# Eight layer normalisations by halves of the rows, and a context turned on TensorE

**Trace summary.** How to read it: one execution, slowest core, us unless ns; L and a number is a source line. 1 busy time by engine, 2 the same in 40 slices (tenths; PEclk the granted TensorE clock), 3 DMA queues, 4 the chain that set the end, 5 groups by cost and what they waited for, 6 DMA issues and landing times.

```text
span 2683.1 us, 40890 instructions
## 1 busy us (share of the span) xinstructions
PE 2441.5 (91%) x13984; PEld 2064.6 (77%) x13984; DVE 1300.1 (48%) x2687; ACT 1251.9 (47%) x3021; POOL 745.6 (28%) x689
## 2 busy tenths in 40 slices
PE   4799999998999879979899999977999999988997
PEld 2688888887888668858688888854888888877886
DVE  4666666665321143354444444455666666664112
ACT  2466666663211124534466666632666666652111
POOL 4444444432200121223311111103444444423002
PEclk7899999997999978979899999988999999997998
DMA  6422222011379630002101101000000100003996
GB/s 183 128 75 74 74 74 74 27 37 37 106 264 323 229 106 1 0 24 78 36 28 32 36 27 41 22 11 14 28 27 28 30 29 31 22 29 115 351 364 217
DMA packets 121211, 230.46 MB, mean 86 GB/s; under 512 B 11018, under 2 KB 62346, under 8 KB 120231
## 3 DMA queue, kind: packets, MB, share of 16 engines
q1 hardware_dynamic: 110084, 193.89, 21.9%
q0 software_dynamic: 11040, 35.40, 4.1%
HBM read 199.37 MB, written 47.19 MB: 92 GB/s over the span
## 4 chain that ended last, share of the span: by engine, by line
PE 72%; DVE 8%; ACT 8%; issue 6%; POOL 3%; DMA 2%; SPq 0%; ACTq 0%; DVEq 0%; POOLq 0%
PE bank L682 33%; PE bank L956 8%; PE bank L825 7%; PE bank L723 5%; PE bank L969 4%; PE bank L813 3%; PE bank L697 2%; DVE turned L1580 1%; DVE ctx_lo L1632 1%; ACT ctx_hi L1258 1%; ACT sq L1185 1%; ACT qb_hi L1239 1%; DMA rope_r<-in_tabs_r 1%; PE bank L1156 1%; PE bank L859 1%
## 5 line engine op out<-in xcount | busy, mean ns | idle before, releaser
L1243 ACT ACTIVATE probs<-bank,nmax 112x375 f32<-112x375 f32 x384 | 219.8, 572 | 316.0 <-DVE nmax L1615 315.3
L825 PEld LDWEIGHTS bank<-probs_t,kv_r 125*128 125x128 f32 x2304 | 309.1, 191 | 63.7 <-issue 51.1
L1615 DVE TENSOR_REDUCE nmax<-bank 112x1 f32<-112x375 f32 x384 | 209.2, 545 | 275.7 <-PE bank L682 274.2
L825 PE MATMUL bank<-probs_t,kv_r 125*128 125x112 f32 x2304 | 317.2, 274 | 2.4 <-DVE ctx_lo L1632 1.3
L2000 POOL TENSOR_TENSOR qb<-qb,turned 128x448 f32<-128x448 f32 x192 | 215.1, 1150 | 337.0 <-DVE turned L1580 337.0
L1558 DVE TENSOR_TENSOR x<-x,bank 128x448 f32<-128x448 f32 x416 | 248.9, 615 | 30.1 <-PE bank L682 22.5
L1248 ACT ACTIVATE probs<-probs,prec 112x375 f32<-112x375 f32 x384 | 233.4, 608 | 55.3 <-DVE prec L1621 51.6
L956 PEld LDWEIGHTS bank<-xt_blk,blk_gu 128*128 128x128 f32 (+1 forms) x1936 | 223.9, 188 | 26.2 <-issue 26.2
L813 PEld LDWEIGHTS bank<-ident,probs 112*125 112x125 f32 x1152 | 179.1, 188 | 81.1 <-ACT probs L1248 32.6
L956 PE MATMUL bank<-xt_blk,blk_gu 128*128 128x128 f32 (+1 forms) x1936 | 225.3, 276 | 3.1 <-ACT xt_blk L1353 3.1
L813 PE MATMUL bank<-ident,probs 112*125 112x112 f32 x1152 | 189.8, 273 | 13.8 <-ACT probs L1248 11.8
(11 more groups left out here) (236 smaller groups left out, 5149.1 us busy)
## 6 DMA issues: line engine op xcount, KB each, us to landing
blk_gu<-in_L_gu SPq DMA_DIRECT2D x29, 1024.0 KB, 7.1
blk_gu<-gu_flat SPq DMA_DIRECT2D x21, 1408.0 KB, 7.2
w_vo<-in_L_vo SPq DMA_DIRECT2D x48, 320.0 KB, 2.8
blk_dn<-in_L_dn SPq DMA_DIRECT2D x29, 512.0 KB, 7.0
x_blk<-xg SPq DMA_DIRECT2D x50, 256.0 KB, 7.2
yg<-y_blk POOLq DMA_DIRECT2D x50, 256.0 KB, 6.1
w_q<-in_L_q SPq DMA_DIRECT2D x48, 256.0 KB, 2.9
gu_flat<-in_L_gu SPq DMA_DIRECT2D x22, 512.0 KB, 5.1
```

The source lines that it names most:

```text
L825: mm = pe.matmul(bank[7][:, (b % BH) * S:(b % BH + 1) * S], kv_r[:, b, c, :], probs_t[:, b % 2, c, :], start=(c == 0), stop=(c == KC - 1))
L1243: act.activation(probs[:, b % 2, :], bank[4 + b % 2][0:S, 0:L], ACT.Exp, bias=nmax[:, b:b + 1], scale=1.0, accum_out=psum_e[:, b:b + 1]).t ...
L1615: dve.tensor_reduce(nmax[:, b:b + 1], bank[4 + b % 2][0:S, 0:L], AX_X, ALU.max, negate=True)\
```

**Starting point.**

| | before |
|---|---|
| time, median of 3 runs | 2684.41 us |
| profiled execution, its own time | 2684.91 us |
| its span | 2683.1 us |
| TensorE (PE) busy | 2441.5 us, 91% |
| VectorE (DVE) busy | 1300.1 us, 48% |
| ScalarE (ACT) busy | 1251.9 us, 47% |
| GpSimd (POOL) busy | 745.6 us, 28% |
| mean granted TensorE clock | 0.942 |

**Task.**

```python
def _layernorm(x, axis=-1, eps=1e-05):
    m = jnp.mean(x, axis=axis, keepdims=True)
    v = jnp.var(x, axis=axis, keepdims=True)
    return (x - m) / jnp.sqrt(v + eps)
...
    x = x + _L0_xattn_ref(_layernorm(x, axis=-1), ctx_512, L0_xattn_Wq, L0_xattn_w_kc_q, L0_xattn_w_kc_kv, L0_xattn_W_qr, L0_xattn_W_kr, L0_xattn_Wo)
    x = x + _L0_ffn_ref(_layernorm(x, axis=-1), L0_ffn_gate_weight, L0_ffn_w_gate, L0_ffn_w_up, L0_ffn_w_down, L0_ffn_sw_gate, L0_ffn_sw_up, L0_ffn_sw_down)
    x = x + _L1_xattn_ref(_layernorm(x, axis=-1), ctx_512, L1_xattn_Wq, L1_xattn_Wkv_expand, L1_xattn_Wout)
    x = x + _L1_ffn_ref(_layernorm(x, axis=-1), L1_ffn_up_weight, L1_ffn_down_weight, L1_ffn_up_scale, L1_ffn_down_scale, L1_ffn_output_scale)
    x = x + _L2_xattn_ref(_layernorm(x, axis=-1), ctx_512, L2_xattn_Wq, L2_xattn_w_kc_q, L2_xattn_w_kc_kv, L2_xattn_W_qr, L2_xattn_W_kr, L2_xattn_Wo)
    x = x + _L2_ffn_ref(_layernorm(x, axis=-1), L2_ffn_weight, L2_ffn_bias)
    x = x + _L3_xattn_ref(_layernorm(x, axis=-1), ctx_512, L3_xattn_Wq, L3_xattn_w_kc_q, L3_xattn_w_kc_kv, L3_xattn_W_qr, L3_xattn_W_kr, L3_xattn_Wo)
    x = x + _L3_ffn_ref(_layernorm(x, axis=-1), L3_ffn_gate_w, L3_ffn_expert_bias, L3_ffn_shared_gate_w, L3_ffn_shared_up_w, L3_ffn_shared_down_w, L3_ffn_experts_gate_up, L3_ffn_experts_down)
```

**Patch.** The normalisation is split into functions of one half (mean, centre, squares, variance, spread, scale), which are called from within the layers: the first half of the next normalisation in the tail of a layer, the second half in the head of the layer that reads it. The sum of squares is partly done by column matmuls that accumulate (against a matrix `share`), partly by adding pairs on GpSimd or VectorE. The row form of the context is no longer loaded and rotated: TensorE transposes the rotated transposed form, ScalarE copies it. The low part of x in the first normalisation is made on VectorE; the first head of each latent attention takes its slots in another order. The five ternary steps move from the head of the sign layer to the expert blocks of the first routed layer, the loads of the causal attention's weights start earlier, the last round of the sign layer is unrolled, and in the routed layers the logits are formed half by half around the first shared round.

```diff
 FOLD_SLOTS = [(["ww", "q0"], []), (["q1"], []), (["wb"], []), (["t4"], ["t5"]),
               (["t6"], ["t7"]), (["v0", "v1"], []), (["p0"], ["o0", "o1"]), (["o2"], ["o3", "p1"])]
+
+ROPE_FIRST = [(["ww", "q0"], []), (["a0", "b0"], ["c0", "q1"]), ([], []), ([], ["a1"]),
+              (["b1"], []), (["c1"], []), (["p0"], []), ([], ["p1"])]
+FOLD_FIRST = [(["ww", "q0"], []), (["wb"], ["p0", "q1"]), ([], []), ([], []), ([], []), ([], []), ([], []), ([], ["p1"])]
 SPLIT_AFTER = 5
 
...
+
+LN_BANKS = {0: ((3, 3, 2), (4, 4, 5)), 1: ((4, 4, 5), (6, 6, 5)), 2: ((3, 3, 0), (7, 7, 6)), 3: ((2, 5, 4), (6, 6, 7))}
+LN_BANKS |= {4: ((0, 3, 1), (4, 4, 5)), 5: LN_BANKS[1], 6: LN_BANKS[0], 7: LN_BANKS[1]}
+
+LN_ADDS = {(s, h): (1, False) for s in range(8) for h in range(2)}
+LN_ADDS |= {(1, 1): (2, False), (2, 0): (2, True), (2, 1): (2, False), (3, 0): (2, True), (4, 0): (0, False),
+            (5, 1): (2, False), (7, 1): (2, False)}
+
+
+def adds_until(s, h):
+
+    return sum(n for at, (n, _) in LN_ADDS.items() if at <= (s, h))
+
...
         def half(h):
             return slice(h * HT, (h + 1) * HT)
 
+        def diag(h):
+            return sq[0:S, 1, half(h)]
+
+        def add_pair(eng, s, h, k):
+            eng.wait_ge(ln_squared, HALVES * C * s + C * h + 2 * k + 2)
+            eng.tensor_tensor(sq[:, 2 * k, half(h)], sq[:, 2 * k, half(h)], sq[:, 2 * k + 1, half(h)], ALU.add)\
+               .then_inc(ln_summed, 1)
+
         def queries(b):
             return slice(b * S, (b + 1) * S)
 
...
                 sp.dma_start(rot_t[DC // 2:DC, :, :], ctx_t[0:DC // 2]).then_inc(ctx_loaded, 16)
                 sp.dma_start(rope_t[:, :, :], tabs_k).then_inc(ctx_loaded, 16)
                 sp.dma_start(kv_t[:, :, 0:L], ctx_t).then_inc(ctx_loaded, 16)
-                sp.dma_start(kv_r[:, :, :, :], ctx_r).then_inc(ctx_loaded, 16)
-                sp.dma_start(rope_r[:, :, :, :], tabs_r).then_inc(ctx_loaded, 16)
 
             def latent_loads(n):
 
...
+                if n == 0:
+                    sp.wait_ge(zero_set, 1)
+                    sp.dma_start(xg.rearrange("(j p) d -> p j d", p=P),
+                                 zero[:, :].unsqueeze(1).broadcast_to([P, max(NBLK), D])).then_inc(zeroed, 16)
+
                 def head_loads(h):
...
 
         @block.tensor
         def _(pe):
-            def layer_norm(s):
-
-                if s == 0:
-                    pe.wait_ge(consts_set, 2)
-                for h in range(HALVES):
-                    layer_input_ready(pe, s, early=(h == 0))
-                    for c in range(C):
-                        mm = pe.matmul(bank[h][:, 0:HT], ones[:, :], x[:, c, half(h)], start=(c == 0), stop=(c == C - 1))
-                        if s in (2, 4) and h == 0 and c == 0:
-                            mm.then_inc(dn_used, 1)
-                    mm.then_inc(ln_mean, 1)
-
-                for b in range(B):
-                    if b % BH == 0:
-                        pe.wait_ge(ln_summed, 6 * s + 3 * (b // BH + 1))
-                    mm = pe.matmul(bank[2][0:S, b:b + 1], sq[:, 0, queries(b)], ones[:, 0:1], start=True, stop=True)
-                    if b % BH == BH - 1:
-                        mm.then_inc(ln_var, 1)
-
-                for h in range(HALVES):
-                    pe.wait_ge(ln_step[h], 6 * s + 6)
-                    pe.matmul(bank[3 + h][:, 0:HT], one[0:S, :],
-                              diag[:, h * BH:(h + 1) * BH, :].rearrange("s b t -> s (b t)"),
-                              start=True, stop=True).then_inc(ln_spread, 1)
+            def mean(s, h):
+
+                if s == 0 and h == 0:
+                    pe.wait_ge(consts_set, 3 + BH)
+                layer_input_ready(pe, s, early=(h == 0))
+                for c in range(C):
+                    mm = pe.matmul(bank[LN_BANKS[s][h][0]][:, 0:HT], ones[:, :], x[:, c, half(h)], start=(c == 0), stop=(c == C - 1))
+                    if s in (2, 4) and h == 1 and c == 0:
+                        mm.then_inc(dn_used, 1)
+                mm.then_inc(ln_mean, 1)
+
+            def variance(s, h):
+
+                pairs, _ = LN_ADDS[s, h]
+                chunks = [c for c in range(C) if c % 2 == 0 or c // 2 >= pairs]
+                o = bank[LN_BANKS[s][h][2]]
+                for c in chunks:
+                    if c // 2 < pairs:
+                        pe.wait_ge(ln_summed, adds_until(s, h) - pairs + c // 2 + 1)
+                    else:
+                        pe.wait_ge(ln_squared, HALVES * C * s + C * h + c + 1)
+                    for b in range(BH):
+                        mm = pe.matmul(o[0:S, h * BH:(h + 1) * BH], sq[:, c, queries(h * BH + b)], share[:, b, :],
+                                       start=(c == 0 and b == 0), stop=(c == chunks[-1] and b == BH - 1))
+                mm.then_inc(ln_var, 1)
+
+            def spread(s, h):
+
+                pe.wait_ge(ln_step[h], 6 * s + 6)
+                pe.matmul(bank[LN_BANKS[s][h][1]][:, 0:HT], one[0:S, :], diag(h), start=True, stop=True).then_inc(ln_spread, 1)
 
...
+                    def turn_context():
+                        pe.wait_ge(rope_k_step, 2)
+                        for b in range(B):
+                            if b >= 4:
+                                pe.wait_ge(kv_r_kept, b - 3)
+                            for c in range(KC):
+                                mm = pe.transpose(bank[4 + b % 4][0:KP, c * DC:(c + 1) * DC], kv_t[:, b, c * KP:(c + 1) * KP],
+                                                  ident[:, :])
+                            mm.then_inc(kv_turned, 1)
+
                     for b, (before, after) in enumerate(slots):
                         if a is not None:
                             scores(b)
...
-                pe.wait_ge(x_split[0], C * (splits_before[s] + 1))
+                        if n == 0 and first and b == SPLIT_AFTER:
+                            turn_context()
+                        if p is None and a is None and b == 1:
+                            mean(s + 1, 0)
+
                 run_latent(pe, table[n], ring_at[f"lat{n}"], head)
 
...
                     if first:
-                        turn_tokens(range(0, 3))
+                        logits(0)
+                        hidden(i, 0, 0, first, lambda: variance(s, 1))
+                        if n == 0:
+                            hidden(i, 0, 1, first, lambda: spread(s, 1))
+                        else:
+                            spread(s, 1)
+                            hidden(i, 0, 1, first)
+                        logits(1)
+                        turn_tokens(range(B))
                         ranks()
-                    hidden(i, 0, 1, first)
-                    if first:
-                        turn_tokens(range(3, 6))
-                    if not first:
+                    else:
+                        hidden(i, 0, 0, first)
+                        hidden(i, 0, 1, first)
                         down(i - 1, 1, r0, ws_dn, [])
                     hidden(i, 1, 0, first)
...
             def ternary_layer(s):
-                pe.wait_ge(ln_done, HALVES * C * (s + 1))
                 pe.wait_ge(w2_tern, W2_STEPS)
                 for h in range(HALVES):
+                    pe.wait_ge(ln_done, HALVES * C * s + C * (h + 1))
                     for m in range(C):
                         for c in range(C):
                             mm = pe.matmul(bank[h * C + m][:, 0:HT], w2s[:, c, m * P:(m + 1) * P], xn[:, c, half(h)],
                                            start=(c == 0), stop=(c == C - 1))
                         mm.then_inc(t2_ready, 1)
-
-            layer_norm(0)
-            latent_attention(0, True, 0)
-            layer_norm(1)
+                        if h == 0 and m == 0:
+                            variance(s, 1)
+                        if h == 0 and m == 2:
+                            spread(s, 1)
+                        if h == 1 and m == 0:
+                            mean(s + 1, 0)
+                        if h == 1 and m == 2:
+                            variance(s + 1, 0)
+
+            def second_ahead(s):
+                def run():
+                    variance(s, 1)
+                    spread(s, 1)
+                return run
+
+            mean(0, 0)
+            mean(0, 1)
+            variance(0, 0)
+            variance(0, 1)
+            spread(0, 0)
+            latent_attention(0, True, 0, None, lambda: spread(0, 1))
+            variance(1, 0)
+            mean(1, 1)
+            spread(1, 0)
             glu_layer(0, "glu0", 1)
-            layer_norm(2)
+            spread(2, 0)
+            mean(2, 1)
             plain_attention(2)
-            layer_norm(3)
+            mean(3, 1)
             sign_layer(3)
-            layer_norm(4)
-            latent_attention(1, False, 4)
-            layer_norm(5)
+            spread(4, 0)
+            latent_attention(1, False, 4, lambda: mean(4, 1), second_ahead(4))
+            variance(5, 0)
+            mean(5, 1)
```

(199 more changed lines are left out.)

362 lines of the change are left out of this document (183 added, 179 removed).

**Estimate beforehand.** The prediction took TensorE to bound the kernel, standing still where the change acts. Prologue 28, normalisations 60 and ternary steps 7 sum to 95 us off 2684, so 2589 us, range 2545 to 2630.

**After the run.** Run time went down by 2.4%.

The changed kernel takes 2617.53 us (median of 4 runs, 2614.68 to 2619.09) against 2680.62 us of the kernel before (4 runs, 2676.47 to 2685.08): ratio 0.9763, 95% interval 0.974 to 0.9786, so 63 us less. The profiled execution has a span of 2612.9 us (2683.1 before) and a mean granted clock of 0.956 (0.942).

What follows compares the result with a forecast made beforehand.

Steps and rivals of the forecast that it cites:

- the prologue: Start to first head: without row loads, first projection some 20 us sooner, first scores 25 to 30 us sooner; 28 us taken.
- the normalisations: Seven relays between layers, some 16 us each, 115 us in all; 8 to 9 us of each gained, 60 us taken.
- the ternary steps: Head of the sign layer: the steps leave it, where VectorE was busy 16.84 us of 20; 7 us gained.
- half of the relay under matmuls of the neighbouring layers: In each normalisation: half hidden under matmuls, first half's tail, scaling and split still bare; 8 to 9 us gained of each.
- The routing: Routed layers: routing starts later relative to the shared rounds, so a little may return as a wait for scattered blocks; unsized.

**Why the prediction was right in the time and wrong in the account.**

The kernel became faster by 63 us, to 2617.5, where 95 us, to 2589, was forecast with a range up to 2630. The main cause was one that the forecast did not name.

**The missing term: the heads, 41 us.** In each head of the three latent attentions ScalarE now makes the high part of the first half of the context ahead of 1.5 us of splits that were due later, and TensorE waits less for the low part that VectorE derives from it. In a head of the first and the last attention it had been idle 0.92 us there and no longer is, and such a head takes 1.17 us less (33.14 to 31.97); a head of the second takes 0.52 us less (28.15 to 27.63). With this move alone in the kernel before, the time fell from 2683.2 to 2642.0 us; with it alone taken back in the changed kernel, the time rose from 2617.5 to 2660.1. That is 41 to 43 of the 63 us, and the main cause. The row for it was there, the first in the list of TensorE's waits: 46.3 us for the context's low part, in 51 waits. The forecast looked at the prologue, the normalisations and the ternary steps, and took the repeated heads as untouched.

**The prologue: 28 us forecast, 11 to 17 measured.** The step said that the first projection would come some 20 us sooner, and the first scores 25 to 30, once the row loads and GpSimd's queue were out of the way, the transposes of the context and their copies included. TensorE before, then after: the projection of the second half, which waited for its low part.

```profile
56.51 0.74 PE L682 MATMUL bank<-x_hi,ws_q_hi 128*128 128x448 f32 x1 [18.63 <-POOL x_lo L1985]
```

```profile
45.96 0.74 PE L717 MATMUL bank<-x_hi,ws_q_hi 128*128 128x448 f32 x1 [4.45 <-DVE x_lo L1668]
```

It came 10.5 us sooner, and the first scores only 0.7 (80.70 against 81.36). What failed is the price of the new work in between. VectorE rotates the context (6.5 us) ahead of the first query turns. Then TensorE's second twelve context transposes stand ahead of the queries' projection and wait for ScalarE's copies:

```profile
68.20 2.92 PE L877 MATMUL bank<-ident,kv_t 128*125 128x128 f32 x12 [8.95 <-ACT kv_r L1402]
```

GpSimd's first three low parts of the queries, for which that projection had waited before (71.15, start at 71.25), were made by 61.43; it started at 70.78. What either is worth was not tried apart. What was gained lies behind the first scores: in the kernel before, VectorE reduced the first of them only after rotating the rows,

```profile
93.05 0.54 DVE L1615 TENSOR_REDUCE nmax<-bank 112x1 f32<-112x375 f32 x1
```

where now it does so at 81.62. The first addition to x came 12.4 us sooner, and 11 to 17 us sooner over the four profiles with this prologue (99.88 to 105.33, against 116.75).

**The normalisations and the ternary steps: 60 and 7 us forecast, some 14 measured.** With the heads' move taken back, the stretch from the second latent attention over the ternary layer to the third is 13.3 us shorter than before, and the other stretches beyond the prologue together 0.4 us shorter. The forecast took each of seven normalisations, a relay from engine to engine, for some 16 us of TensorE's time, and 8 to 9 us of it as gained. The step that failed is "half of the relay under matmuls of the neighbouring layers". The chain of waits of the changed kernel at the head of the sign layer:

```profile
1127.23 3.27 PE bank L677 x8
...
1132.46 3.53 PE bank L717 x16
1135.99 2.28 PE bank L693 x24
...
1141.06 1.88 PE bank L700 x2
...
1142.96 0.63 DVE xn L1674
...
1144.27 1.60 POOL x_lo L2170 x2
...
1146.45 2.23 POOL x_lo L2170 x2
...
1148.72 1.49 PE bank L717 x3
```

The relay of the second half alone takes 21.5 us from the attention's last addition (1127.18) to where TensorE goes on (1148.72); both halves together had taken 22.9 (1162.05 to 1184.99). Only 3.53 us of the layer's own matmuls lie in it. In the kernel before one half's squares and sums ran while the other half was on another engine, so halving did not halve the relay. Its last 5.8 us are the scaling and the split of the second half, with four low parts on GpSimd; TensorE's list of waits has this wait three times, 17.4 us in all, at the heads of the sign layer and of the second and third latent attention. In the kernel before the only such wait was in the prologue; at these three heads the second half's low part was made under the first half's matmuls. The granted clock did not return here either: it is 0.68 from 1140 to 1160, where TensorE goes on, and was 0.67 from 1180 to 1200 before. This reading is from the traces and was not tried apart.

Apart from the routed layers, only at the ternary layer is there enough work to lie over a half: 64 matmuls, 26.2 us of the chain of waits. There TensorE starts on the layer 7.5 us after the attention's last addition (1740.93 to 1748.42), against 21.9 before (1782.13 to 1804.02), and the mean granted clock of the stretch is 0.91, against 0.82.

**The ternary steps: 7 us forecast, one wait of 3.5 us gone.** The five ternary steps of VectorE left the head of the sign layer. There the kernel before shows its last step, GpSimd's low part of the layer's hidden values beside it, and TensorE, which went on right after that one (1197.98, 1198.08):

```profile
1193.87 3.12 DVE L1879 TENSOR_TENSOR w2s<-w2s,w2t 128x2048 f32<-128x2048 f32 x1
1194.81 3.17 POOL L2038 TENSOR_TENSOR hid_lo<-hid,hid_hi 128x448 fp32r<-128x448 f32 x1
1198.08 0.71 PE L682 MATMUL bank<-hid_hi,ws_dn_hi 128*128 128x448 f32 x1 [3.50 <-issue]
```

In the changed kernel this wait is gone, and such a low part takes 1.13 to 1.17 us. The stretch from the causal attention's end over the sign layer to the next attention hardly shows it: 193.5 us before, 192.3 after. The rest of TensorE's waiting there was the relay's: the steps started at 1185.23, when it had ended (1184.99). That the 3.5 us come from the steps alone was not tried apart.

**The routing.** The forecast said that a little of the gain may return as a wait for scattered blocks. In the last layer nearly all of it did: from the attention's last addition to the first scatter it is 47.1 us after and 47.3 before, TensorE's wait for the first scattered block grew from 4.1 to 9.9 us, and from the eighth normalisation to the end it is 281.4 us against 281.8. With the second half and all logits set ahead of the shared round, the scatters started 56.7 us after the attention and the whole took 18 us longer. So the cover itself is worth some 10 us in each routed layer; but in the kernel before, by its trace, the token turns lay between the products of that round, so that this time was covered as well.

The range held by luck: a term that was left out (41 us) stood in for two that were sized too large (28 and 67 us, against some 11 and 14).

**What to carry to other kernels.**

Read the list of waits of the repeated body before sizing a rebuild of what stands between: a wait of about 1 us in each of 48 heads, worth 41 us, outweighed seven normalisations. In an in-order engine, put the instruction whose result another engine waits for ahead of those that are due later; here that is one edit of two lines. In these traces a relay cut in halves gained where the work beside it was as long as the relay of one half (26.2 us against some 21), and next to nothing where it was 3.5 us; the two halves had already overlapped each other, so that one alone took nearly as long as both.

**What the runs showed of the hardware.**

An addition of GpSimd took 4.2 us in the first head of the changed kernel in place of 1.15, so that three of them take 6.75 us (in order of time, the changed kernel's GpSimd; the three just ahead took 3.35 and are as large):

```profile
58.08 3.35 POOL L2191 TENSOR_TENSOR qb_lo<-qb,qb_hi 128x448 fp32r<-128x448 f32 x3
61.36 6.75 POOL L2185 TENSOR_TENSOR qb<-qb,turned 128x448 f32<-128x448 f32 x3
```

VectorE ran one subtraction meanwhile, with both inputs in SBUF:

```profile
61.70 3.96 DVE L1788 TENSOR_TENSOR kv_t_lo<-kv_t,kv_t_hi 128x3008 fp32r<-128x3008 f32 x1
```

The long addition spans 62.45 to 66.65 and ends 1 us after VectorE's instruction, as if it had begun only then. In the kernel before, a subtraction of GpSimd of the same size took 3.17 us beside an addition of VectorE with both inputs in SBUF. The Trainium skill, "SBUF — State Buffer", section "Who interferes with whom", says that a VectorE instruction with two SBUF inputs contends with a GpSimd instruction that reads SBUF; this trace agrees, with 4.2 us in place of 1.15.
